# Moving a tile's transposes behind the next tile's matmuls in a transformer layer on eight cores

## The chip, the cores and the metric

The kernel runs on one Trainium2 chip, on all 8 cores. Each core computes one of the 8 sequences of the batch with all of the weights, and no core waits for another. The metric is device time in microseconds (us), that of the slowest core.

## The reference

One layer, in float32, for x of 8 x 2048 x 2048 (16 heads of 128):

```python
    def _L0_attn_ref(x, Wqkv, bqkv, Wo, bo):
        ...
        kqv = x @ Wqkv + bqkv
        ...
        attn = jax.nn.softmax(scores, axis=2)
        out = jnp.einsum('bnkq,bknh->bqnh', attn, v)
        out = out.reshape(b, s, NUM_HEADS * HEAD_SIZE)
        return out @ Wo + bo
    def _L0_ffn_ref(x, w_gate_up, w_proj):
        ...
        h = jax.nn.silu(gate) * up
        hn = rms_norm(h)
        wq_p = ternary_quant(w_proj)
        return jnp.einsum('bsh,dh->bsd', hn, wq_p)
    x = L0_attn_x
    x = x + _layernorm(_L0_attn_ref(_layernorm(x, axis=-1), L0_attn_Wqkv, L0_attn_bqkv, L0_attn_Wo, L0_attn_bo), axis=-1)
    x = x + _layernorm(_L0_ffn_ref(_layernorm(x, axis=-1), L0_ffn_w_gate_up, L0_ffn_w_proj), axis=-1)
```

The change lies between the last two lines: the projection `out @ Wo + bo`, its layer norm, the addition to x (called x1 below), the second layer norm, and a transposition that brings the normalised x1 into the layout that the feed-forward part reads.

## The kernel before

The program is a row of stages. Each ends with a flush: the first instruction of every engine in a stage waits for all engines and queues of the stage before. The stages are: layer norm and transposition of x; the V projection (L385); attention head by head; the stage of this change (lines 603 to 684, called the seam below); quantisation of the feed-forward weights together with the gate and up matmuls (L891, L897); the projection down (L1038) with the last norm.

The seam works on 16 tiles `ti` of 128 tokens. The weights `wo_sb` are loaded once, before the first tile. For each tile, in the order in which the program lists it:

- L632, SyncE's queue (SP): `acb` is loaded, the attention output of this tile, 0.5 MB in pieces of 256 bytes. There are two buffers, so tile ti may overwrite what the matmuls of tile ti-2 have read.
- L638, TensorE (PE): 64 matmuls of 128x512 into `ps_wo`, which is four PSUM banks and exists once. L645: 4 matmuls that add the bias.
- L649, ScalarE (ACT): copies `ps_wo` into `wo_t`, which exists once.
- `ln_stats` (L296 to L317): sum on VectorE (DVE), sum of squares on ACT, a few operations on single columns, square root on ACT.
- L654, SP: loads the tile of x into `xt3` (one buffer, 1 MB). L657 and L660, DVE: normalise `wo_t`, add x, giving `x1t`. L663, ACT's queue: stores x1.
- `ln_stats` once more, now of `x1t`. L668, DVE: the normalised tile in bf16, `lnt3` (two buffers).
- L676, PE: 16 transposes of `lnt3` into `pt3` (two banks). L682, DVE: two copies of `pt3` into `ln3fm`, which the next stage reads.

Each engine runs its instructions in the order of the program. A small class, `Builder`, derives the waits from the names that an operation reads and writes, and emits one wait on a semaphore (L151) for each operation that it depends on and that is not yet known to be done. TensorE doesn't wait for itself. The load of `acb` depends on all 64 matmuls that read the buffer last, so SP executes a wait for each of them ahead of L632.

In the order before, the transposes of tile ti stand on PE between the matmuls of tile ti and those of tile ti+1.

Of the kernel before, what the change touches and what calls it, by code (L numbers as in the profile page):

```python
# [7 lines left out]
F32 = mybir.dt.float32  # L8
BF16 = mybir.dt.bfloat16
AF = mybir.ActivationFunctionType  # L10
ALU = mybir.AluOpType
# [3 lines left out]
D = 2048  # L15
# [3 lines left out]
NT = S // 128  # L19
# [175 lines left out]
def build_nc(dump=()):  # L195
    nc = bass.Bass("TRN2", target_bir_lowering=False)
# [24 lines left out]
    with contextlib.ExitStack() as ctx:  # L221
        ident_b = ctx.enter_context(nc.sbuf_tensor("ident_b", [128, 128], BF16))
# [15 lines left out]
        b = Builder(nc, ctx)  # L238
# [15 lines left out]
        for t, key in ((ident_b, "idb"), (ident_f, "idf")):  # L254
            b.op("gpsimd", lambda g, t=t: g.memset(t[:], 0.0), writes=(key,))
            b.op("gpsimd", aff(t, ALU.not_equal, 1.0, 0, [[-1, 128]], 1),
                 reads=(key,), writes=(key,))
# [32 lines left out]
        def ln_stats(xap, xkey, scr, scrkey, width, par=0):  # L290
            o = par * 8
            def c(i):
                return stat[:, o + i:o + i + 1]
            def k(i):
                return f"st{par}_{i}"
            b.op("vector", lambda v: v.reduce_sum(c(0), xap, axis=AX.X),  # L296
                 reads=(xkey,), writes=(k(0),))
            b.op("scalar", lambda s: s.activation(scr, xap, AF.Square,
                                                  accum_out=c(1)),
                 reads=(xkey,), writes=(scrkey, k(1)))  # L300
            b.op("vector", lambda v: v.tensor_scalar(c(2), c(0),
                                                     1.0 / width, None, ALU.mult),
                 reads=(k(0),), writes=(k(2),))
            b.op("vector", lambda v: v.tensor_scalar(c(3), c(1),
                                                     1.0 / width, None, ALU.mult),
                 reads=(k(1),), writes=(k(3),))
            b.op("vector", lambda v: v.tensor_tensor(c(4), c(2), c(2), ALU.mult),
                 reads=(k(2),), writes=(k(4),))
            b.op("vector", lambda v: v.tensor_tensor(c(5), c(3), c(4),
                                                     ALU.subtract),  # L310
                 reads=(k(3), k(4)), writes=(k(5),))
            b.op("vector", lambda v: v.tensor_scalar(c(5), c(5),
                                                     LN_EPS, None, ALU.add),
                 reads=(k(5),), writes=(k(5),))
            b.op("vector", lambda v: v.reciprocal(c(6), c(5)),
                 reads=(k(5),), writes=(k(6),))
            b.op("scalar", lambda s: s.activation(c(7), c(6), AF.Sqrt),  # L317
                 reads=(k(6),), writes=(k(7),))
            return c(2), c(7), (k(2), k(7))
# [82 lines left out]
        with contextlib.ExitStack() as s2:  # L402
# [31 lines left out]
            for n in range(NH):  # L434
                par = n % 2
# [170 lines left out]
        with contextlib.ExitStack() as s3:  # L606
            wo_sb = s3.enter_context(nc.sbuf_tensor("wo_sb", [128, ND * D], BF16))
            acb = [s3.enter_context(nc.sbuf_tensor(f"acb{i}", [128, D], BF16))
                   for i in range(2)]
            wo_t = s3.enter_context(nc.sbuf_tensor("wo_t", [128, D], F32))  # L610
            xt3 = s3.enter_context(nc.sbuf_tensor("xt3", [128, D], F32))
            x1t = s3.enter_context(nc.sbuf_tensor("x1t", [128, D], F32))
            lnt3 = [s3.enter_context(nc.sbuf_tensor(f"lnt3{i}", [128, D], BF16))
                    for i in range(2)]
            scr3 = s3.enter_context(nc.sbuf_tensor("scr3", [128, D], F32))
            sb_bor = s3.enter_context(nc.sbuf_tensor("sb_bor", [1, D], BF16))
            ps_wo = s3.enter_context(nc.psum_tensor("ps_wo", [128, D], F32))
            b.dmaop("gpsimd", lambda e: e.dma_start(out=sb_bor[:], in_=bo_d),
                    writes=("bor",))
            pt3 = [s3.enter_context(nc.psum_tensor(f"pt3{i}", [128, 1024], BF16))  # L620
                   for i in range(2)]
            for g4 in range(4):
                b.dmaop("gpsimd", lambda e, g4=g4:
                        e.dma_start(
                            out=wo_sb[:].rearrange("p (b c) -> p b c", c=D)[:, g4 * 4:(g4 + 1) * 4, :],
                            in_=_r3(wo_d)[:, g4 * 4:(g4 + 1) * 4, :]),
                        writes=(("wo_sb", g4),))
            for ti in range(NT):
                ab = acb[ti % 2]
                ak = f"acb{ti % 2}"  # L630
                b.dmaop("sync", lambda e, ti=ti, ab=ab:
                        e.dma_start(out=ab[:].rearrange("p (b c) -> p b c", c=128),  # L632
                                    in_=_r3(attn_d[:, ti * 128:(ti + 1) * 128])),
                        reads=("attn_d",), writes=(ak,))
                for ac in range(ND):
                    for dc in range(4):
                        b.op("tensor", lambda t, dc=dc, ac=ac, ab=ab:
                             t.matmul(ps_wo[:, dc * 512:(dc + 1) * 512],  # L638
                                      ab[:, ac * 128:(ac + 1) * 128],
                                      wo_sb[:, ac * D + dc * 512: ac * D + (dc + 1) * 512],  # L640
                                      start=(ac == 0), stop=False),
                             reads=(ak, ("wo_sb", ac // 4)), writes=(("ps_wo", dc),))
                for dc in range(4):
                    b.op("tensor", lambda t, dc=dc:
                         t.matmul(ps_wo[:, dc * 512:(dc + 1) * 512], ones_r1b[:],  # L645
                                  sb_bor[:, dc * 512:(dc + 1) * 512],
                                  start=False, stop=True),
                         reads=("o1b", "bor"), writes=(("ps_wo", dc),))
                b.op("scalar", lambda s: s.activation(wo_t[:], ps_wo[:],  # L649
                                                      AF.Identity),  # L650
                     reads=tuple(("ps_wo", c) for c in range(4)), writes=("wo_t",))
                m, inv, mk = ln_stats(wo_t[:], "wo_t", scr3[:], "scr3", D, par=ti % 2)
                b.dmaop("sync", lambda e, ti=ti:
                        e.dma_start(out=xt3[:], in_=x_d[ti * 128:(ti + 1) * 128, :]),  # L654
                        writes=("xt3",))
                b.op("vector", lambda v, m=m, inv=inv:
                     v.tensor_scalar(wo_t[:], wo_t[:], m, inv, ALU.subtract, ALU.mult),  # L657
                     reads=("wo_t",) + mk, writes=("wo_t",))
                b.op("vector", lambda v:
                     v.tensor_tensor(x1t[:], wo_t[:], xt3[:], ALU.add),  # L660
                     reads=("wo_t", "xt3"), writes=("x1t",))
                b.dmaop("scalar", lambda e, ti=ti:
                        e.dma_start(out=x1_d[ti * 128:(ti + 1) * 128, :], in_=x1t[:]),  # L663
                        reads=("x1t",), writes=("x1_d",))
                m3, inv3, mk3 = ln_stats(x1t[:], "x1t", scr3[:], "scr3", D, par=ti % 2)
                lt3, lt3k = lnt3[ti % 2], f"lnt3{ti % 2}"
                b.op("vector", lambda v, m3=m3, inv3=inv3, lt3=lt3:
                     v.tensor_scalar(lt3[:], x1t[:], m3, inv3, ALU.subtract, ALU.mult),  # L668
                     reads=("x1t",) + mk3, writes=(lt3k,))
                for half in range(2):  # L670
                    pb = pt3[half]
                    pk = f"pt3{half}"
                    for j in range(8):
                        dc = half * 8 + j
                        b.op("tensor", lambda t, dc=dc, pb=pb, j=j, lt3=lt3:
                             t.transpose(pb[:, j * 128:(j + 1) * 128],  # L676
                                         lt3[:, dc * 128:(dc + 1) * 128],
                                         ident_b[:]),
                             reads=(lt3k, "idb"), writes=(pk,))
                    dst = ln3fm_v[:, half * 8:half * 8 + 8, ti * 128:(ti + 1) * 128]  # L680
                    b.op("vector", lambda v, pb=pb, dst=dst:
                         v.tensor_copy(dst, pb[:].rearrange("p (b c) -> p b c", c=128)),  # L682
                         reads=(pk,), writes=("ln3fm",))
            b.flush()

        with contextlib.ExitStack() as s4:
# [398 lines left out]
```

How the kernel before makes its waits and increments, by code:

```python
            def body(engine, ops=ops, fl=fl, eng=eng):  # L135
                first = True
                for o in ops:
                    if first:
                        for sid, sem, val in barrier:
                            if val > 0 and fl.get(sid, 0) < val:
                                engine.wait_ge(sem, val)
                                fl[sid] = val
                        first = False
                    for kind, d in o.deps:
                        if kind == "e":
                            sem, sid, val = self.esem[d.eng], ("e", d.eng), d.inc_val
                        else:
                            lane, done, _ = d.dma_val
                            sem, sid, val = self.dsem[d.eng][lane], ("d", d.eng, lane), done
                        if fl.get(sid, 0) < val:
                            engine.wait_ge(sem, val)
                            fl[sid] = val
                    if o.dma:
                        lane, done, gate = o.dma_val
                        sid = ("d", eng, lane)
                        if gate > 0 and fl.get(sid, 0) < gate:
                            engine.wait_ge(self.dsem[eng][lane], gate)
                            fl[sid] = gate
                        o.emit(engine).then_inc(self.dsem[eng][lane], 16)
                    else:
                        ins = o.emit(engine)
                        if o.inc:
                            ins.then_inc(self.esem[eng], 1)
```

## Time and profile before

| | before |
|---|---|
| median of 2 runs | 6871.19 us |
| the two runs | 6779.03 and 6963.35 us |
| the profiled execution | 6766.98 us |
| span of its slowest core (core 1) | 6765.4 us |
| spans of the 8 cores | 6727.0 to 6765.4 us |
| PE busy, share of the span | 5002.3 us, 74% |
| DVE busy | 3478.7 us, 51% |
| the seam, first matmul to last copy | about 2637.8 to 3209.9 us |

The span is the time from the first to the last instruction of a core, and the profiled execution's own time is 1.6 us longer than it. Rows of the trace give start and duration in us from the span's start. "Idle before" is the time for which the engine had nothing to do ahead of an instruction, with what ended that time. PE's clock has two levels, 1.2 and 2.4 GHz, and the profile gives the granted one as a share of 2.4 GHz.

### The profile page before, as it was taken

Reading aid. Unit: us, or ns where it says so; the run is one execution under the profiler, and the core shown is the slowest. Engines: PE = TensorE matmul, PEld = TensorE weight load, DVE = VectorE, ACT = ScalarE, POOL = GpSimd, SP = SyncE. Lnnn points to the kernel's source line nnn. Section 1 sums busy time; section 2 is a strip of 40 time slices with the busy share of each in tenths; the row PEclk is TensorE's granted clock in tenths of the full one; section 3 lists DMA queues with packets and bytes.
Section 4 is the critical chain, followed back from the end, with each engine's and each line's share of the span. In section 5 each row is a group of like instructions: output and inputs, shape, how many; then the busy total and the mean of one; then the engine's idle time right before and its main releaser. Section 6 shows DMA issues by size and latency. Waiting matters only on the chain.

```text
span 6765.4 us, 70513 instructions; the slowest of 8 cores (6727.0 to 6765.4 us)
## 1 busy us (share of the span) xinstructions
PE 5002.3 (74%) x20273; PEld 1999.6 (30%) x20273; DVE 3478.7 (51%) x3734; ACT 1306.5 (19%) x1206; POOL 1184.5 (18%) x514
## 2 busy tenths in 40 slices
PE   2986666666665664555488888888888888799799
PEld 1431121112111211222133333333333333344344
DVE  5123333333333332333688888888898986000233
ACT  2012222222222221111122222222222221000000
POOL 0000000000000000000343343434444442000010
PEclk9986676667666765777799999999999999899899
DMA  4210110001000103222444445454544442643765
GB/s 117 33 14 11 14 13 10 11 11 17 10 11 11 17 4 81 78 78 66 59 63 75 66 67 74 63 78 63 78 63 75 67 72 42 173 98 83 223 171 150
DMA packets 460749, 424.02 MB, mean 63 GB/s; under 512 B 370256, under 2 KB 386640, under 8 KB 450128
## 3 DMA queue, kind: packets, MB, share of 16 engines
q0 software_dynamic: 369088, 218.13, 22.1%
q1 hardware_dynamic: 84080, 158.38, 7.8%
q10 hardware_dynamic: 7200, 42.99, 1.6%
q8 instruction: 170, 2.79, 0.2%
q14 instruction: 211, 1.73, 0.1%
HBM read 436.25 MB, written 117.44 MB: 82 GB/s over the span
## 4 chain that ended last, share of the span: by engine, by line
PE 57%; DVE 23%; issue 9%; ACT 7%; DMA 2%; SPq 2%; DVEq 1%; ACTq 0%; POOL 0%; another core or an unknown queue 0%; POOLq 0%
PE ps_f L1038 12%; PE ps_g L891 8%; PE ps_u L897 8%; PE ps_s L452 4%; ACT ptb L589 4%; PE ps_wo L638 4%; DVE s L800 4%; PE pv L385 3%; PE ps_a L452 3%; DVE rden_b L540 3%; PE ps_s L529 3%; DVE den_sb L533 3%; PE ps_s L576 3%; DVE cp L809 3%; DVE aw L813 2%
## 5 line engine op out<-in xcount | busy, mean ns | idle before, releaser
L891 PE MATMUL ps_g<-ln3fm,wgq 128*128 128x512 bf16 x4096 | 1579.9, 386 | 0.0
L897 PE MATMUL ps_u<-ln3fm,wuq 128*128 128x512 bf16 x4096 | 1577.3, 385 | 0.0
L1038 PE MATMUL ps_f<-wph,hcb 128*128 128x512 bf16 x4096 | 899.0, 383 | 94.1 <-DMA wph<-s_wpq 64.9
L533 DVE TENSOR_TENSOR den_sb<-ps_s,den_sb 1x512 f32<-1x512 f32 (+3 forms) x640 | 382.8, 598 | 592.5 <-PE ps_s L529 548.2
L1038 PEld LDWEIGHTS ps_f<-wph,hcb 128*128 128x128 bf16 x4096 | 402.8, 99 | 589.9 <-issue 117.4
L897 PEld LDWEIGHTS ps_u<-ln3fm,wuq 128*128 128x128 bf16 x4096 | 406.4, 99 | 496.5 <-issue 33.0
L891 PEld LDWEIGHTS ps_g<-ln3fm,wgq 128*128 128x128 bf16 x4096 | 406.1, 99 | 495.5 <-issue 32.2
L800 DVE TENSOR_SCALAR s<-ps_bq 128x512 bf16<-128x512 f32 x744 | 497.2, 681 | 39.8 <-DVE s L800 0.5
L529 PE MATMUL ps_s<-ptb,ones_col 128*1 128x512 bf16 (+3 forms) x640 | 239.1, 488 | 374.2 <-ACT ptb L589 374.2
L817 DVE TENSOR_TENSOR cp<-cp,aw 128x2048 bf16<-128x2048 bf16 x186 | 455.3, 2448 | 20.1 <-DVE aw L813 0.9
L589 ACT ACTIVATE ptb<-ps_s,bias_col 128x2048 bf16<-128x2048 f32 (+15 forms) x256 | 298.9, 1168 | 858.1 <-PE ps_s L576 686.9
L826 POOL TENSOR_TENSOR wgq<-cp,s 128x2048 bf16<-128x2048 bf16 x62 | 296.4, 4781 | 947.0 <-PE ps_g L891 947.0
L1047 DVE TENSOR_SCALAR ffn_t<-ps_f,inv_col 128x512 f32<-128x512 f32 x64 | 48.0, 751 | 803.7 <-PE ps_f L1038 800.3
L903 ACT ACTIVATE sg<-ps_g 128x512 bf16<-128x512 f32 x256 | 145.0, 591 | 1208.2 <-PE ps_g L891 1032.0
L496 POOL MEMSET den_sb<- 1x2048 f32 x16 | 28.7, 1794 | 1904.0 <-DVE rden_b L540 1904.0
L795 PE MATMUL ps_bq<-aw,bdiag 128*128 128x512 bf16 x744 | 230.9, 392 | 165.0 <-ACT aw L723 104.4
L576 PE MATMUL ps_s<-q_sb,k_sb 128*128 128x512 bf16 (+3 forms) x640 | 287.0, 524 | 77.4 <-DVE den_sb L533 76.5
L826 POOL TENSOR_TENSOR wpq<-cp,s 128x2048 bf16<-128x2048 bf16 x62 | 251.4, 4055 | 369.1 <-DVE cp L817 369.1
L906 DVE TENSOR_TENSOR h_buf<-sg,ps_u 128x512 bf16<-128x512 bf16 x256 | 174.2, 680 | 253.5 <-ACT sg L903 205.0
L544 PE MATMUL ps_s<-rden_b,ones_r1f 1*128 1x512 f32 x128 | 130.7, 1122 | 221.9 <-DVE rden_b L540 221.9
L638 PE MATMUL ps_wo<-wo_sb,acb 128*128 128x512 bf16 x1024 | 257.5, 418 | 44.2 <-DMA wo_sb<-wo 44.2
L477 DVE TENSOR_REDUCE cbuf<-ps_s 1x1 f32<-1x2048 f32 x16 | 36.5, 2279 | 475.6 <-PE ps_s L472 475.6
(159 smaller groups left out, 5505.5 us busy)
## 6 DMA issues: line engine op xcount, KB each, us to landing
hcb<-s_h POOLq DMA_DIRECT2D x32, 2048.0 KB, 18.7
xt<-x SPq DMA_DIRECT2D x32, 1024.0 KB, 7.4
wg<-w1t POOLq DMA_DIRECT2D x64, 512.0 KB, 9.8
wu<-w1t POOLq DMA_DIRECT2D x64, 512.0 KB, 12.5
wp<-wpt POOLq DMA_DIRECT2D x64, 512.0 KB, 13.8
s_h<-h_buf SPq DMA_DIRECT2D x64, 512.0 KB, 5.4
wph<-s_wpq SPq DMA_DIRECT2D x16, 2048.0 KB, 27.1
s_wpq<-wpq SPq DMA_DIRECT2D x62, 512.0 KB, 3.0
```

Of the source, the lines that this page charges most:

```text
L452: t.matmul(P[:, tc * 512:(tc + 1) * 512], wb[:, dc * 128:(dc + 1) * 128], ln1fm_v[:, dc, tc * 512:(tc + 1) * 512], start=(dc == 0), stop=( ...
L529: t.matmul(ps_s[0:1, a:a + w], ones_col[:], pb[:, a:a + w], start=True, stop=True),
L533: v.tensor_tensor(den_sb[:, a:a + w], ps_s[0:1, a:a + w], den_sb[:, a:a + w], ALU.add),
L576: t.matmul(ps_s[:, a:a + w], k_sb[:, j * 128:(j + 1) * 128], q_sb[:, a:a + w], start=True, stop=True),
L589: s.activation(pb[:, t0:], ps_s[:, t0:], AF.Exp, bias=bias_col[:], scale=1.0),
L638: t.matmul(ps_wo[:, dc * 512:(dc + 1) * 512], ab[:, ac * 128:(ac + 1) * 128], wo_sb[:, ac * D + dc * 512: ac * D + (dc + 1) * 512], start= ...
L800: v.tensor_single_scalar(S1[:, c * 512:(c + 1) * 512], ps_bq[:, bank * 512:(bank + 1) * 512], 1e-8, ALU.max),
L817: v.tensor_tensor(C[:], C[:], A[:], ALU.subtract),
L826: gp.tensor_tensor(out[:], C[:], S1[:], ALU.mult),
L891: t.matmul(pg[:], wgqb[:, dc * 128:(dc + 1) * 128], ln3fm_v[:, dc, tc * 512:(tc + 1) * 512], start=(dc == 0), stop=(dc == ND - 1)),
L897: t.matmul(pu[:], wuqb[:, dc * 128:(dc + 1) * 128], ln3fm_v[:, dc, tc * 512:(tc + 1) * 512], start=(dc == 0), stop=(dc == ND - 1)),
L1038: t.matmul(pb[:], hb[:, hc * 128:(hc + 1) * 128], wph[:, hc * 1024 + dc * 512: hc * 1024 + (dc + 1) * 512], start=(hc == 0), stop=(hc == N ...
```

## The change

`wo_t` gets a second buffer, and the transposes of a tile with their two copies go into a function that is called one tile later: behind the matmuls of tile ti, and ahead of the copy of `ps_wo` in the program's order, the transposes of tile ti-1 are issued. Those of the last tile follow after the loop. The work is the same: 16 x 16 transposes and 16 x 2 copies. The loads, the stores, the norms and their order among themselves stay.

```diff
-            wo_t = s3.enter_context(nc.sbuf_tensor("wo_t", [128, D], F32))
+            wo_t = [s3.enter_context(nc.sbuf_tensor(f"wo_t{i}", [128, D], F32))
+                    for i in range(2)]
...
+                def emit_tr3(ti):
+                    lt3, lt3k = lnt3[ti % 2], f"lnt3{ti % 2}"
+                    for half in range(2):
+                        pb = pt3[half]
+                        pk = f"pt3{half}"
+                        for j in range(8):
+                            dc = half * 8 + j
+                            b.op("tensor", lambda t, dc=dc, pb=pb, j=j, lt3=lt3:
+                                 t.transpose(pb[:, j * 128:(j + 1) * 128],
+                                             lt3[:, dc * 128:(dc + 1) * 128],
+                                             ident_b[:]),
+                                 reads=(lt3k, "idb"), writes=(pk,))
+                        dst = ln3fm_v[:, half * 8:half * 8 + 8,
+                                      ti * 128:(ti + 1) * 128]
+                        b.op("vector", lambda v, pb=pb, dst=dst:
+                             v.tensor_copy(dst,
+                                           pb[:].rearrange("p (b c) -> p b c", c=128)),
+                             reads=(pk,), writes=("ln3fm",))
+
+                if ti > 0:
+                    emit_tr3(ti - 1)
+                wt3, wt3k = wo_t[ti % 2], f"wo_t{ti % 2}"
-                b.op("scalar", lambda s: s.activation(wo_t[:], ps_wo[:],
-                                                      AF.Identity),
-                     reads=tuple(("ps_wo", c) for c in range(4)), writes=("wo_t",))
+                b.op("scalar", lambda s, wt3=wt3: s.activation(wt3[:], ps_wo[:],
+                                                               AF.Identity),
+                     reads=tuple(("ps_wo", c) for c in range(4)), writes=(wt3k,))
...
-                for half in range(2):
-                    pb = pt3[half]
-                    pk = f"pt3{half}"
-                    for j in range(8):
...
+            emit_tr3(NT - 1)
             b.flush()
```

## Rows read from the trace of the kernel before

**Rows 1.** Waits between 2697 and 3191: who waited for whom, total, times, longest
```profile
PE pt L676 <- DVE lnt L668: 220.7, 14, 16.3
```
**Rows 2.** Timeline of one tile: start, us, engine, line, operation, count, idle before
```profile
2932.40 1.35 DVE L668 TENSOR_SCALAR lnt<-x1t,stat 128x2048 bf16<-128x2048 f32 x1 [0.46 <-ACT stat L317]
...
2933.89 1.86 PE L676 MATMUL pt<-ident_b,lnt 128*128 128x128 bf16 x16 [15.63 <-DVE lnt L668]
...
2935.55 15.82 PE L638 MATMUL ps_wo<-wo_sb,acb 128*128 128x512 bf16 x64
2935.93 0.69 DVE L682 COPY ln3fm<-pt 128x1024 bf16<-128x1024 bf16 x1 [0.23 <-PE pt L676]
...
2951.30 1.03 PE L645 MATMUL ps_wo<-sb_bor,ones_r1b 1*128 1x512 bf16 x4
2952.43 1.88 ACT L649 ACTIVATE wo_t<-ps_wo 128x2048 f32<-128x2048 f32 x1 [20.14 <-PE ps_wo L645]
...
2954.41 2.29 DVE L296 TENSOR_REDUCE stat<-wo_t 128x1 f32<-128x2048 f32 x1 [17.79 <-ACT wo_t L649]
...
2962.38 0.34 SPq L654 DMA_DIRECT2D xt<-x  x1
...
2965.99 0.37 SPq L632 DMA_DIRECT2D acb<-s_attn  x1
...
2966.76 1.34 DVE L668 TENSOR_SCALAR lnt<-x1t,stat 128x2048 bf16<-128x2048 f32 x1 [0.46 <-ACT stat L317]
...
2968.25 1.86 PE L676 MATMUL pt<-ident_b,lnt 128*128 128x128 bf16 x16 [15.92 <-DVE lnt L668]
```
**Rows 3.** Chain that ended last: start, us, what; 64 matmuls of a head, of the seam's last tile
```profile
445.27 13.83 PE ps_a L452 x64
...
3174.63 15.64 PE ps_wo L638 x64
```
**Rows 4.** Stretches: length, busy (count) of PE, PEld, DVE, ACT, POOL; granted clock, DMA share, GB/s
```profile
2637.00:2680.00 43.00, 23.37 (x68) 8.13 (x68) 0.00 (x0) 0.67 (x1) 0.00 (x0) 0.70 0.84 154
2697.00:3191.00 494.00, 273.27 (x1253) 127.80 (x1251) 179.54 (x268) 88.03 (x98) 0.00 (x0) 0.75 0.24 75
2713.00:2731.40 18.40, 2.77 (x21) 2.06 (x22) 12.03 (x18) 6.29 (x7) 0.00 (x0) 0.62 0.33 119
445.00:459.00 14.00, 14.00 (x66) 6.17 (x63) 0.00 (x0) 5.16 (x3) 0.00 (x0) 1.00 0.00 1
3436.00:3440.00 4.00, 2.94 (x8) 0.99 (x8) 3.79 (x7) 0.00 (x0) 2.96 (x4) 0.70 0.74 216
3400.00:5700.00 2300.00, 2009.54 (x8703) 846.37 (x8702) 2032.36 (x1741) 571.04 (x479) 939.25 (x355) 0.97 0.45 69
```
**Rows 5.** Timeline of PE in the stage after the seam: a pause
```profile
3435.93 0.38 PE L850 MATMUL ps_q<-h2b,ones_col 128*1 128x512 bf16 x1 [1.80 <-DVE sumh L855]
```
**Rows 6.** SP's waits at L151 from 2962 to 2967: count, duration in ns, first, last
```profile
L151 SPq EVENT_SEMAPHORE  x66: 17/17/17, 2962.3 to 2965.9; - x66
```
**Rows 7.** Issue to landing, min/median/max: acb (L632), then xt3 (L654)
```profile
DMA to landing us min/median/max: 5.2/6.5/54.6
...
DMA to landing us min/median/max: 7.3/7.8/14.9
```
**Rows 8.** Timeline of the first tile's end and of the last tile's
```profile
2678.21 1.03 PE L645 MATMUL ps_wo<-sb_bor,ones_r1b 1*128 1x512 bf16 x4
2679.33 1.28 ACT L649 ACT_TABLE_LOAD   x1 [66.95 <-PE ps_wo L645]
2680.62 1.88 ACT L649 ACTIVATE wo_t<-ps_wo 128x2048 f32<-128x2048 f32 x1
...
2694.47 0.38 SPq L632 DMA_DIRECT2D acb<-s_attn  x1
...
3190.20 1.03 PE L645 MATMUL ps_wo<-sb_bor,ones_r1b 1*128 1x512 bf16 x4
...
3209.19 0.69 DVE L682 COPY ln3fm<-pt 128x1024 bf16<-128x1024 bf16 x1 [0.23 <-PE pt L676]
```

More of the change, by code:

```diff
@@ L648, in build_nc @@
                          reads=("o1b", "bor"), writes=(("ps_wo", dc),))
-                b.op("scalar", lambda s: s.activation(wo_t[:], ps_wo[:],
-                                                      AF.Identity),
-                     reads=tuple(("ps_wo", c) for c in range(4)), writes=("wo_t",))
-                m, inv, mk = ln_stats(wo_t[:], "wo_t", scr3[:], "scr3", D, par=ti % 2)
+                def emit_tr3(ti):
[22 more added lines that the diff above has]
+                     reads=tuple(("ps_wo", c) for c in range(4)), writes=(wt3k,))
+                m, inv, mk = ln_stats(wt3[:], wt3k, scr3[:], "scr3", D, par=ti % 2)
                 b.dmaop("sync", lambda e, ti=ti:
@@ L655, in build_nc @@
                         writes=("xt3",))
[L656 to L661, printed above, removed]
+                b.op("vector", lambda v, m=m, inv=inv, wt3=wt3:
+                     v.tensor_scalar(wt3[:], wt3[:], m, inv, ALU.subtract, ALU.mult),
+                     reads=(wt3k,) + mk, writes=(wt3k,))
+                b.op("vector", lambda v, wt3=wt3:
+                     v.tensor_tensor(x1t[:], wt3[:], xt3[:], ALU.add),
+                     reads=(wt3k, "xt3"), writes=("x1t",))
                 b.dmaop("scalar", lambda e, ti=ti:
@@ L669, in build_nc @@
                      reads=("x1t",) + mk3, writes=(lt3k,))
-                for half in range(2):
-                    pb = pt3[half]
-                    pk = f"pt3{half}"
-                    for j in range(8):
[L674 to L683, printed above, removed]
+            emit_tr3(NT - 1)
             b.flush()
```

## The prediction

> **What bounds the kernel now.** I read first who waited for whom in the seam. PE's transposes (L676) wait 220.7 us for `lnt3` (L668) in 14 tiles, 15.8 us each [rows 1]. The timeline of one tile says why [rows 2]: the matmuls end with the bias at 2951.30 + 1.03 = 2952.33, ACT's copy of `ps_wo` starts 0.10 us later, and from there norm, addition and second norm run until `lnt3` ends at 2966.76 + 1.34 = 2968.10. Only then come the transposes, at 2968.25, and behind them in PE's order the next tile's matmuls. So for 15.8 us of each tile PE does nothing, and in the matmuls DVE and ACT do nothing but the two copies of `pt3`. The seam is one serial chain: 1.86 of transposes, 15.6 of matmuls [rows 3], 1.03 of bias, 0.10, then 15.67 from copy to `lnt3`, 0.15, together 34.4. The last bias matmul ends at 2679.24 in the first tile and at 3191.23 in the last [rows 8]: 511.99 us for 15 steps, 34.13 each. PE is granted 0.75 of its clock over the seam, and 0.62 in a pause between tiles [rows 4]; the matmuls, which take 13.83 us for 64 of the same shape at a clock of 1.00 [rows 3, 4], take 15.6 here since each burst starts at 1.2 GHz.
>
> **The change part by part.**
>
> *The second `wo_t`.* It takes away a wait of ACT's copy for the addition of the tile before. That addition ends at about 2962.3, the next copy in ACT's order comes at the earliest after the second square root near 2966.7 [rows 2]. So I cost it at nothing, in either direction: even with one buffer the wait would be over.
>
> *The transposes, one tile later.* PE now runs matmuls(k), transposes(k-1), matmuls(k+1). What matmuls(k+1) still wait for is ACT's copy(k), since `ps_wo` exists once, and their `acb`. No work is removed. Three loops remain, and the longest sets the step.
>
> Loop 1, PE and ACT's copy: 64 matmuls, 13.83 (all at 2.4 GHz) to 15.64 (a start at 1.2 GHz) [rows 3]; bias 1.03, 0.10 to the copy, 1.88, and 0.10 again to whoever it releases [rows 2]. Sum 16.94 to 18.75. The transposes (1.86 at 1.2 GHz, not more) stand beside the 2.08 of the copy and cost nothing; without that cover they would cost their 1.86.
>
> Loop 2, DVE: from the first sum, at 2954.41, to the end of `lnt3`, 13.69; 0.15 to the transposes; from their start at 2933.89 to the end of the second copy of `pt3`, 2935.93 + 0.69, 2.73 [rows 2]. Sum 16.57, with 0.1 for the handover 16.6. These two copies now stand in DVE's queue ahead of the sum over the next `wo_t`: when the transposes start at the end of the matmuls, the sum starts up to 2.73 - 2.08 = 0.65 late, and with faster transposes less; I take 0.4, from 0 to 0.7. `lnt3` is then ready 2.08 + 0.4 + 13.69 + 0.15 = 16.3 us after its tile's matmuls ended. That is before the end of the next tile's matmuls under loop 1, but by only 0.6 us where that loop is shortest.
>
> Loop 3, the load of `acb`. In SP's queue the load for tile k+2 stands behind the load of x for tile k+1, which waits for the addition of tile k. Behind that load SP executes 66 waits in 3.6 us [rows 6], one for each matmul that read the buffer, though all are long over. So `acb`(k+2) is issued at 2965.99, 13.56 us after copy(k) started [rows 2], and lands 6.5 us later in the median [rows 7]. Before, that was hidden: 2965.99 + 6.5 is 2972.5, and it is needed a full tile later. After the change this becomes the thing that is late next. From the start of copy(k): 13.56 + 0.4 (the late sum) + 6.5, then matmuls(k+2), 13.83 to 15.64, 1.03 and 0.10 to copy(k+2): 35.4 to 37.2 for two tiles, with 0.65 in place of 0.4 at the upper end 37.5. That is 17.7 to 18.75 a tile. With the shortest landing, 5.2, it is 17.1; with the longest load of such a kind that stands in these rows outside the first tile's, 14.9 for xt3 [rows 7], and the clock halfway, 22.4.
>
> Of the clock the rows say: a pause of 1.80 us in the next stage [rows 5] is followed by a stretch at 0.70 [rows 4], yet that stage has 0.97 over 2300 us. The new pause is 2.08 us plus up to 1.5 for a late `acb`, with the transposes in it. I take a start at 1.2 GHz in half of the tiles: loop 1 gives 17.85, loop 3 gives 18.2, and the step is 18.2 us.
>
> One rule speaks against this. The Trainium skill, TensorE: Matmul & The Clock Gate, section A second HAM failure mode: psum-queue depth-cycling, says that short pauses of TensorE between groups of matmuls make its clock fall back, and that each burst then pays for warming up again. By it every tile would keep the 15.64 and the step would be 18.75; by the row with 0.97 it would be 17.7. It is the first rival below.
>
> *The ends.* The first copy has a table load ahead of it and ends at 2682.50 [rows 8]. matmuls(1) then run from 2682.6 instead of 2697.7; their `acb` is long there. They start cold and end 15.64 + 1.03 later, at 2699.3: 20.0 for the first step. `acb`(2), issued at 2694.47 as before [rows 8], lands at 2701.0, and loop 3 is in force from there. Behind the last matmuls 3209.88 - 3191.23 = 18.65 us remain as now, plus up to 0.65 for the copies ahead of the sum; I take 0.4. The stage after begins with a wait for all engines and merely shifts.
>
> *The sum.* Before 511.99; after 20.0 + 14 x 18.2 + 0.4 = 275.2; saved 237 us. Against the profiled execution, 6766.98, that is 6530. The faster of the two runs shown, 6779.03, lies 12 us above the profiled one, and their median, 6871, 104 above. I predict 6540, with the smaller of the two put on.
>
> **The rivals.**
>
> *Every tile starts at 1.2 GHz.* For it: the pause row and the 0.62 [rows 4, 5]. Against it: 0.97 with many such pauses. Step 18.75: 8 us less saved, 6548.
>
> *The landing gets slower.* The three transfers of a tile come in half the time: the seam's DMA share of 0.24 and 75 GB/s [rows 4] would become 0.45 and 140. For it: the 14.9 of xt3. Against it: the next stage runs at a share of 0.45 throughout [rows 4], and the order of the three stays. Step up to 22.4: 59 us less saved, 6599.
>
> *The wait on DVE's chain does not go away.* That would be so if `lnt3`(k-1) were later than the end of matmuls(k); they would then stand in front of matmuls(k+1) as they do now. Loop 2 would have to double from 16.6 to over 30, by ACT or DVE slowed by the matmuls beside them. Against it: in the next stage DVE is busy 2032 of 2300 us beside dense matmuls [rows 4]. Between 25.5 and 34 a step the time is 6644 to 6767, within 2%.
>
> *Slower than before.* The one place where a step can exceed 34.1 is loop 3: each us of landing costs half a us a tile, 7 us in all. With the clock halfway, 0.4 + 13.56 + 14.74 + 1.13 = 29.8 and the landing make two tiles. It decides against the change from a landing of 40 us on, where the step is 35.1 and eats up what the first step and the ends save. One landing took 54.6 [rows 7]: the step would be 42.2, the time 6767 + 99 + 12 = 6878. But that load was issued with those of the weights, at a DMA share of 0.84 [rows 4]. Over 2% slower would want some 60 us.
>
> **How the numbers follow.** The likeliest case, steps of 16.9 to 18.5, has 0.60 and its own range is 6520 to 6550: 14 x 1.3 = 18 us below 6540 and 14 x 0.3 = 4 above it, and some 5 for the spread of runs. Every tile cold: 0.20. A slower landing: 0.12. No real gain: 0.05. Slower: 0.03, a third of it by over 2%. The range reaches from 6510 (loop 1 alone, 16.94, on the profiled execution: 6512) to 6640. The upper end takes in the landing's bound and runs that spread as the two before: 6530 + 104 = 6634. A change of about 2%, 135 us, is what can be told from none; that needs a step below 25.5. Faster by over 2%: 0.92, within 2%: 0.07, slower by over 2%: 0.01.
>
> **What would show it.** Starts of the bias matmuls about 18.2 apart. PE's wait for `lnt3` near nothing. PE's first matmul of a tile released by the landing of `acb`, 0 to 2 us behind copy's end: then loop 3 is right; released by ACT's copy instead: loop 1. The granted clock of the seam above 0.85: the clock's part is right; bursts of 15.6 in all tiles: the first rival. `acb` landing in 5 to 8 us: the second is wrong. The transposes in 0.9 to 1.9 us right behind the bias. The prediction fails if L668 still releases PE late, or if another stage moves by more than some 15 us.

## The result, and the profile after

The changed kernel is faster: the ratio of its time to that of the kernel before is 0.9669, with a 95% interval of 0.9653 to 0.9686. On the 6767 us of the profiled execution before that is 224 us saved (212 to 235); forecast were 237. The medians over all runs, 6927.37 us before (10 runs, 6763 to 7040) and 6682.31 us after (11 runs, 6539 to 6848), hold executions in which one die's cores were granted a lower clock and took longer, which the ratio leaves out. The median after, 6682, lies above my range of 6510 to 6640.

The rows below are of a further profiled execution of the changed kernel, of 6554 us (first run of the experiments, `after_again`). They are from core 2 where nothing else is said. Line numbers moved: the transposes are L658 now, `lnt3` L691, the load of `acb` L633, the matmuls L639, the bias L646, ACT's copy L672.

The waits in the seam: who waited for whom, total, times, longest.

```profile
PE ps_wo L639 <- DMA acb<-s_attn: 16.5, 7, 3.3
PE pt L658 <- DVE lnt L691: 14.9, 1, 14.9
PE ps_wo L639 <- ACT wo_t L672: 10.3, 6, 3.4
PE ps_wo L639 <- ACT scr L298: 6.4, 2, 3.3
```

PE's wait for `lnt3`, 220.7 us in 14 tiles before [rows 1], is left once, at the last tile, where nothing can cover it. In its place PE waits for `acb` in every second tile. (The two waits put down to `scr` are of this kind too: ACT had its copy done by then.) The timeline of two tiles, start and duration in us, with the lines between these left out:

```profile
2688.48 1.03 PE L646 MATMUL ps_wo<-sb_bor,ones_r1b 1*128 1x512 bf16 x4
2689.45 1.07 PE L658 MATMUL pt<-ident_b,lnt 128*128 128x128 bf16 x16
2689.61 1.88 ACT L672 ACTIVATE wo_t<-ps_wo 128x2048 f32<-128x2048 f32 x1 [5.65 <-PE ps_wo L646]
2690.17 1.49 DVE L665 COPY ln3fm<-pt 128x1024 bf16<-128x1024 bf16 x2 [4.76 <-PE pt L658]
2691.59 2.29 DVE L296 TENSOR_REDUCE stat<-wo_t 128x1 f32<-128x2048 f32 x1
2691.85 13.76 PE L639 MATMUL ps_wo<-wo_sb,acb 128*128 128x512 bf16 x62 [1.33 <-ACT wo_t L672]
2699.56 0.34 SPq L677 DMA_DIRECT2D xt<-x  x1
2703.18 0.37 SPq L633 DMA_DIRECT2D acb<-s_attn  x1
2703.67 1.34 DVE L691 TENSOR_SCALAR lnt<-x1t,stat 128x2048 bf16<-128x2048 f32 x1 [0.46 <-ACT stat L317]
2705.54 1.03 PE L646 MATMUL ps_wo<-sb_bor,ones_r1b 1*128 1x512 bf16 x4
2706.50 1.07 PE L658 MATMUL pt<-ident_b,lnt 128*128 128x128 bf16 x16
...
2710.74 15.66 PE L639 MATMUL ps_wo<-wo_sb,acb 128*128 128x512 bf16 x63 [3.17 <-ACT scr L298]
...
2726.33 1.03 PE L646 MATMUL ps_wo<-sb_bor,ones_r1b 1*128 1x512 bf16 x4
```

The transposes now stand right behind the bias and take 1.07 instead of 1.86 [rows 2], since they find PE at 2.4 GHz. From one bias to the next it is 17.06, then 20.79 us, and so on in turn. The short step is PE and ACT's copy alone: the matmuls begin 1.33 after the transposes and run 13.76 for 62 (a record or two of matmuls is missing in each burst, here the first). The long step has a pause of 3.17, ended by the landing of `acb`, and its matmuls then take 15.66 for 63, the time of a burst that starts at 1.2 GHz [rows 3]. The ends of the seam:

```profile
2667.69 1.03 PE L646 MATMUL ps_wo<-sb_bor,ones_r1b 1*128 1x512 bf16 x4
...
2949.01 1.03 PE L646 MATMUL ps_wo<-sb_bor,ones_r1b 1*128 1x512 bf16 x4
...
2968.01 0.69 DVE L665 COPY ln3fm<-pt 128x1024 bf16<-128x1024 bf16 x1 [0.23 <-PE pt L658]
```

The 15 steps take 2949.01 - 2667.69 = 281.3 us here, on the eight cores 281 to 293, 287 in the mean; before it was 511.99 [rows 8], on all cores 511.6 to 513.1. Behind the last bias 18.66 us follow, as before. So the seam gives 225 us, all that the kernel gained. From the seam's last copy to the end of its span a core takes 3545 us before and 3550 after in the mean of the eight, from 3534 to 3570: nothing behind the seam moved by more than that spread. The seam's first matmul starts at 2611 to 2638 us before and at 2616 to 2635 after, so nothing ahead of it moved either. Stretches (length, busy of PE, PEld, DVE, ACT, POOL, granted clock, DMA share, GB/s):

```profile
2668.00:2950.00 282.00, 247.97 (x1227) 112.73 (x1248) 188.77 (x283) 95.64 (x106) 0.00 (x0) 0.95 0.45 139
```

PE is busy for 248 of 282 us against 273 of 494, its clock is 0.95 instead of 0.75, and the DMA share is 0.45 instead of 0.24 [rows 4].

### The profile page after: what moved, and what is told of

Same layout as the page of the kernel before. It is cut to its first block, busy times and chain, and to the rows that moved or that the text cites. A ratio compares the mean times of both kernels' runs of the same rounds, so it can differ in the third digit from the quotient of the medians.

```text
span 6726.3 us, 70513 instructions; the slowest of 8 cores (6557.8 to 6726.3 us)
## 1 busy us (share of the span) xinstructions
PE 5155.4 (77%) x20273; PEld 2025.8 (30%) x20273; DVE 3461.8 (51%) x3734; ACT 1306.1 (19%) x1206; POOL 1185.6 (18%) x514
## 4 chain that ended last, share of the span: by engine, by line
PE 59%; DVE 20%; issue 9%; ACT 7%; DMA 3%; SPq 2%; DVEq 1%; ACTq 0%; POOL 0%; another core or an unknown queue 0%; POOLq 0%
PE ps_f L1048 15%; PE ps_g L901 9%; PE ps_u L907 8%; PE ps_s L452 4%; ACT ptb L589 4%; DVE s L810 4%; PE pv L385 3%; PE ps_a L452 3%; DVE rden_b L540 3%; PE ps_wo L639 3%; DVE den_sb L533 3%; PE ps_s L529 3%; PE ps_s L576 3%; DVE cp L819 3%; PE ps_s L544 2%
## 5 line engine op out<-in xcount | busy, mean ns | idle before, releaser
L1048 PE MATMUL ps_f<-wph,hcb 128*128 128x512 bf16 x4096 | 1083.9, 438 | 87.9 <-DMA hcb<-s_h 51.5
L1048 PEld LDWEIGHTS ps_f<-wph,hcb 128*128 128x128 bf16 x4096 | 445.7, 109 | 725.6 <-issue 725.6
L639 PE MATMUL ps_wo<-wo_sb,acb 128*128 128x512 bf16 x1024 | 245.6, 404 | 83.9 <-DMA wo_sb<-wo 48.5
```

Source lines behind the costliest of these rows:

```text
L639: t.matmul(ps_wo[:, dc * 512:(dc + 1) * 512], ab[:, ac * 128:(ac + 1) * 128], wo_sb[:, ac * D + dc * 512: ac * D + (dc + 1) * 512], start= ...
L1048: t.matmul(pb[:], hb[:, hc * 128:(hc + 1) * 128], wph[:, hc * 1024 + dc * 512: hc * 1024 + (dc + 1) * 512], start=(hc == 0), stop=(hc == N ...
```

## The experiments

The theory ahead of the first four: the long step comes from `acb`, which stands behind the load of x in SP's queue (loop 3 of the prediction). Its rivals: the clock makes the long steps whatever ends the pause; or the transfers share the DMA engines, and `acb` lands late wherever it is issued. Of three kernels below (two waits, the later store, the kernel before with `acb` first) only the steps of the seam are read, core by core, and no time; their runs took 6710 and 6815, 6752 to 6844 and 7010 to 7077 us.

**The changed kernel again.** Its profile stands above.

> The changed kernel once more, for a profile in which no core is disturbed and for the time beside the kernels below. All theories: 6530 to 6560 us, ratio to the kernel before 0.965 to 0.969, 15 steps of the seam in 282 to 287 us instead of 512, alternately 17.1 and 20 to 21 us.

The two runs in the ratio took 6540.73 and 6554.07 us; the interval of this set's ratio (0.9603, 0.9466 to 0.974) holds the 0.9669. The steps alternate on every core. The 15 take 281 to 293 us, on three cores more than the 287 that I expected at most.

**The load of acb first.**

```diff
-                b.dmaop("sync", lambda e, ti=ti, ab=ab:
-                        e.dma_start(out=ab[:].rearrange("p (b c) -> p b c", c=128),
-                                    in_=_r3(attn_d[:, ti * 128:(ti + 1) * 128])),
-                        reads=("attn_d",), writes=(ak,))
+                if ti == 0:
+                    load_acb(0)
...
+                if ti + 1 < NT:
+                    load_acb(ti + 1)
                 b.dmaop("sync", lambda e, ti=ti:
                         e.dma_start(out=xt3[:], in_=x_d[ti * 128:(ti + 1) * 128, :]),
                         writes=("xt3",))
```

> Only the place of one load is changed: acb of tile k+1 is issued on SP ahead of the load of x for tile k instead of behind it. Theory (loop 3, the queue): every second tile waits for acb, which stands behind a load that waits for DVE's addition; without that all steps are 17.1, the 15 steps take 257 to 260 us, some 26 less than the changed kernel, and the time is 6505 to 6530. Rival (the clock): the long steps come from PE's pauses and the clock that falls in them, whatever ends the pause: the steps stay at 18.7 to 18.9 in the mean, a gain of under 5 us. Rival (the landing): acb lands late since three transfers share the DMA engines; moved, it collides with others and x lands late: gain under 10 us and a new wait of DVE's addition L690 or so for x.

All 14 later steps are 17.06 on all eight cores (but one of 17.33 on each), and the 15 take 259.1 to 260.0 us. One tile of it, core 2, and the stretch of 13:

```profile
2713.24 1.03 PE L651 MATMUL ps_wo<-sb_bor,ones_r1b 1*128 1x512 bf16 x4
2713.40 0.36 SPq L631 DMA_DIRECT2D acb<-s_attn  x1
2714.21 1.07 PE L663 MATMUL pt<-ident_b,lnt 128*128 128x128 bf16 x16
...
2716.39 13.97 PE L644 MATMUL ps_wo<-wo_sb,acb 128*128 128x512 bf16 x63 [1.12 <-ACT wo_t L677]
...
2724.59 0.34 SPq L684 DMA_DIRECT2D xt<-x  x1
...
2730.30 1.03 PE L651 MATMUL ps_wo<-sb_bor,ones_r1b 1*128 1x512 bf16 x4
...
2700.00:2930.00 230.00, 213.16 (x1111) 99.55 (x1130) 171.57 (x257) 83.46 (x95) 0.00 (x0) 1.00 0.46 148
```

`acb` for the tile after next is now issued as soon as the last matmul that reads the buffer is done, 11 us ahead of the next load of x, and what releases the matmuls is ACT's copy. The clock is 1.00 throughout, although PE still pauses for 1.12 us between the transposes and the matmuls of each tile. So the cold bursts hang on the wait for `acb` too, and the rival of the clock falls. The rival of the landing falls for this place of the load: `acb` lands 5.0 us after its issue, x in 8.1, and DVE's addition waits for neither. Its shortest run took 6512.67 us; its ratio to the kernel before stands below.

**Two waits instead of 66 ahead of acb's load.**

```diff
-                             reads=(ak, ("wo_sb", ac // 4)), writes=(("ps_wo", dc),))
+                             reads=(("wo_sb", ac // 4),) + (
+                                 (ak,) if (ac, dc) in ((0, 0), (ND - 1, 3)) else ()),
+                             writes=(("ps_wo", dc),))
```

> The changed kernel in which only the first and the last matmul of a tile name acb as read, so that SP executes 2 waits instead of 64 to 66 ahead of the load of acb; PE works in order, so the last one covers the others. Theory (loop 3): acb is issued some 3.2 us earlier, the wait of 2 to 3.4 us in every second tile goes, and steps are 17.1 to 17.6: the 15 steps take 257 to 265 us. Rival (the clock): steps stay at 18.7 to 18.9. Rival (the landing): acb, issued right behind the load of x, lands as late as before, since the engines work through both in turn: steps of 18.3 to 18.9.

Core 2's timeline, and below it, from issue to landing, x and then `acb` (min/median/max):

```profile
2802.68 0.33 SPq L679 DMA_DIRECT2D xt<-x  x1
2802.74 0.33 ACTq L688 DMA_DIRECT2D s_x<-x1t  x1
2803.22 0.37 SPq L633 DMA_DIRECT2D acb<-s_attn  x1
...
2813.78 15.66 PE L639 MATMUL ps_wo<-wo_sb,acb 128*128 128x512 bf16 x63 [3.08 <-ACT scr L298]
...
DMA to landing us min/median/max: 7.2/7.6/10.8
...
DMA to landing us min/median/max: 4.4/9.9/58.2
```

The load is issued 0.54 us behind that of x instead of 3.62, and lands 9.9 us later in the median instead of 6.8. The matmuls start 11.1 us after the issue of x; in the changed kernel it was 2710.74 - 2699.56 = 11.2. The steps stay at 18.5 to 18.8 in the mean on cores 0 to 5, whose granted clock in the seam is 0.95 or 0.96, as in the changed kernel (6 and 7, at 0.80 and with steps of 20.5, are left out). So my theory falls in this part: the 66 waits [rows 6] are real, but they cost nothing. The trace's records of single packets say why. On core 2, in the median of 14 tiles, the first packet of `acb` starts 6.7 us after the issue of x here and 7.0 us in the changed kernel, about when the last packets of x start, which stands ahead of it in the same queue (6.3 and 6.8 us).

**One wo_t.**

```diff
-                wt3, wt3k = wo_t[ti % 2], f"wo_t{ti % 2}"
+                wt3, wt3k = wo_t[0], "wo_t0"
```

> The changed kernel with one buffer wo_t instead of two. Theory: the second buffer was worth nothing, since ACT reaches the copy of ps_wo only after the norm that follows the addition: 15 steps in 282 to 287 us, as in the changed kernel. Rival (the buffer is what lets tiles overlap): the copy waits for the addition of the tile before, and steps grow to over 20 us.

283 to 290 us for the 15 steps, and 6542.73 us in its one run: as the changed kernel. The second buffer is worth nothing, and the whole gain is the order on PE.

**The store of x1 later**, on top of the two waits, to tell what holds `acb`: the rate of the engines for three transfers at once, or the load of x ahead of it in the same queue.

```diff
-                b.dmaop("scalar", lambda e, ti=ti:
-                        e.dma_start(out=x1_d[ti * 128:(ti + 1) * 128, :], in_=x1t[:]),
-                        reads=("x1t",), writes=("x1_d",))
                 m3, inv3, mk3 = ln_stats(x1t[:], "x1t", scr3[:], "scr3", D, par=ti % 2)
+                b.dmaop("scalar", lambda e, ti=ti:
+                        e.dma_start(out=x1_d[ti * 128:(ti + 1) * 128, :], in_=x1t[:]),
+                        reads=("x1t",), writes=("x1_d",))
```

> The kernel with 2 waits ahead of acb's load, in which the store of x1 is issued behind the second norm's square root, some 4 us later, so that acb is queued behind the load of x alone. The run with few waits showed acb issued 3.1 us earlier and landing 3.1 us later after its issue, 11.0 us after the load of x was issued, as with all waits. Theory (the engines' rate): what holds acb is the 2.5 MB of the three transfers, moved at some 225 GB/s; with the store out of its way 1.5 MB take 6.7 to 8 us, acb is there in time, and steps are 17.1 to 17.5. Rival (the queue's order alone: acb waits until the load of x in the same queue has landed, whatever the store does): x lands after some 8 us and acb 3 after it, 11 again: steps of 18.5 to 18.9.

Core 2, with the same two landings, x and then `acb`:

```profile
2762.39 0.33 SPq L679 DMA_DIRECT2D xt<-x  x1
2762.92 0.37 SPq L633 DMA_DIRECT2D acb<-s_attn  x1
2766.23 0.33 ACTq L689 DMA_DIRECT2D s_x<-x1t  x1
...
DMA to landing us min/median/max: 4.9/5.4/13.0
...
DMA to landing us min/median/max: 4.6/7.3/60.0
```

`acb`, still behind x in its queue, lands 7.3 us after its issue, 7.8 after that of x, and the later steps of core 2 are 17.06 (but for 17.13 and 17.33). Nothing of the queue was changed but the 1 MB of the store. So the rival falls as I had put it, with x landing in 8 us whatever the store does: x lands in 5.4 us in the median, with the store beside it in 7.6. But the order of the queue, which I had set against the rate, is there as well: the first packet of `acb` again starts only when the last ones of x do, 4.0 and 4.4 us after x's issue. Both act, one upon the other. The store, from another queue, takes a share of the engines and makes x slower, and `acb` waits in its queue for x. Of cores 0 to 3, which have a granted clock of 0.97 or more in the seam (the others 0.79 to 0.90), the other three have one step of 21 to 24 us each, on core 0 with a wait of 6.0 for `acb`; what made those landings late stays open.

**The kernel before with acb first.**

> The kernel before with acb's load ahead of the load of x, nothing else. Theory: there the load was hidden behind the norms, so the 15 steps of the seam stay at 511 to 513 us. Rival (transfers beside DVE, ACT or PE slow them, whatever waits): over 3 us of difference in the 15 steps.

On cores 4 to 7, whose granted clock in the seam is 0.75 as before, the 15 steps take 511.7 to 513.2 us, as before (the other four, at 0.66 to 0.68, are left out). There the load was hidden; it takes the change to make its place matter.

**The load of acb first, again, and a version bank by bank.** In the second one ACT copies a bank of `ps_wo` while PE fills the next:

```diff
-                for ac in range(ND):
-                    for dc in range(4):
+                for dc in range(4):
+                    for ac in range(ND):
...
+                for c in range(4):
+                    b.op("scalar", lambda s, wt3=wt3, c=c:
+                         s.activation(wt3[:, c * 512:(c + 1) * 512],
+                                      ps_wo[:, c * 512:(c + 1) * 512], AF.Identity),
+                         reads=(("ps_wo", c),), writes=(wt3k,))
```

The first tile keeps the old order, as its weights are still landing.

> The kernel with acb's load first once more, for its time: steps of 17.08 at 2.4 GHz throughout make the seam 25 us shorter than the changed kernel. Expected 6510 to 6530 and a ratio of 0.962 to 0.966 to the kernel before.

> acb's load first, and from the second tile on the matmuls fill one bank of ps_wo after the other (bias included) and ACT copies each bank by itself, so that only the last copy, 0.6 us, stands behind the matmuls. Theory: loop 1 falls from 17.06 to 14.7 + 1.1 for the transposes = 15.8, and the loop over DVE (13.69 of norms, 0.15, some 2.2 for the transposes and their copies) becomes the bound: steps of 16.0 to 16.6, the 15 steps in 243 to 252 us, 6500 to 6520. Rival (ACT: four copies with their fixed cost, queued behind the second square root, end later than one copy): steps stay at 17.0 or grow. Rival (weights: each of acb's 16 blocks is now loaded into PE four times, far apart): no change expected from it, since every matmul loads its weights before too.

With the load first: 0.9629 of the kernel before (0.9599 to 0.9659), and the three runs in this ratio took 6507 to 6522 us. Bank by bank: 0.9615 (0.959 to 0.964), three runs of 6493 to 6507. Its 14 later steps are 16.40 on every core (but one of 16.25 on three). The stretch on core 2:

```profile
2700.00:2900.00 200.00, 200.00 (x1023) 87.54 (x1022) 154.12 (x236) 80.61 (x121) 0.00 (x0) 1.00 0.48 156
```

PE is busy in all of it, at 2.4 GHz, while DVE is busy for 154 of the 200 us: the step is as expected, but the bound is not DVE's loop as I had said; PE itself has no pause left. In the seam this version is 39 us ahead of the changed kernel (247 to 248 us for the 15 steps against 287). Both versions are far ahead of the kernel before. In time, the intervals of the two overlap, and that of the load first touches that of the changed kernel (0.9653 to 0.9686), while that of bank by bank lies below it. In the seam the three are apart: 287, 260 and 248 us.

## Why the prediction was right in its mechanism and wrong in its range

**The wait that goes** was right: transposes one tile later take the norms off PE's path, the step falls from 34.13 to about half, and only the last tile's 14.9 us stay.

**The second wo_t at nothing**: right, shown by the run with one.

**Loop 1**, 16.94 at 2.4 GHz: measured 17.06. **Loop 2** was never the bound, as argued; the late sum, for which I took 0.4, is nothing: the transposes take 1.07, so DVE is through its two copies in time, and the sum starts at 2691.59, 0.10 after ACT's copy ends, as before.

**Loop 3** was named as the thing that is late next, and it is: without it (load of `acb` first) all steps are 17.06. The place in the queue was right, but one term on the path was wrong. I put the 3.6 us of SP's 66 waits there; taking them away changed no step. What holds `acb` is the load of x ahead of it in the queue, and the store of x1, in flight beside x, makes that longer; with all three the matmuls start 11 us after the issue of x. That the sum came out near all the same was luck, as 3.6 + 6.5 stood for it.

**The step**, 18.2, was too short; it is 19.0 in the mean of the cores. The terms for two tiles, by the timeline above, with my own in brackets: 13.57 from ACT's copy to the issue (13.56), 0 for the late sum (0.4), 7.56 to the first matmul (6.5), 15.66 of matmuls (14.74), 1.13 for bias and handover (1.13): 37.9 against 36.3. Two terms were too small, and by about as much, the landing by 1.1 and the clock by 0.9. Of the clock I took a cold start in half of the tiles, as if it fell on them by chance. It falls on the half that waits for `acb`, all but two of the 56 such bursts on the eight cores, and on no other, and only those tiles count in loop 3. 14 x 0.8 = 11 us, and that is nearly all of the difference between the 237 forecast and the 225 of the seam.

**The first rival**, every tile cold, gives nearly the measured step, 18.75, and is wrong all the same: the tiles that don't wait run at 2.4 GHz. The rule of the Trainium skill that stood beside it (TensorE: Matmul & The Clock Gate, A second HAM failure mode: psum-queue depth-cycling) agrees with the trace where the wait for `acb` lengthens the pause, and not for the pause that ACT's copy leaves, 1.12 us, with which the clock stays at 1.00. **A slower landing** was half right: from its issue `acb` landed little later than before (medians of 6.8 to 7.6 on the eight cores against 6.4 to 7.0), far from the 14.9 of the rival, but it was the term that decided. The wait on DVE's chain and the slower case did not come.

**The range** failed, in its last step, its upper end of 6634, rounded to 6640. Against the profiled execution the sum was 6530, and the five shortest of the 11 runs took 6539 to 6558, about where 6540 lies. But the other six took 6682 to 6848, and so the median is 6682, 152 above the sum. For the upper end I had added 104 us, the distance of the median of two runs, 6779 and 6963, from the profiled one. But these two runs were 12 and 196 us above it, and a median of several can lie anywhere between. Over its ten runs the kernel before has a median of 6927, 160 above the profiled execution. With 196 the end would have been 6726, and 6682 inside. Two runs that lie 2.7% apart say that the time has such a spread; half of it is no bound.

## What to carry to other kernels

Where an in-order engine waits for a long chain on others, look for the instructions behind the waiting one that need nothing of the chain, and move the waiting ones behind them; then work out the remaining loops, for the next bound comes at once. When a step is halved, a transfer that was hidden must be timed again from what releases it, with everything in flight beside it: its place in a queue, and what is issued with it, can be worth more than the number of waits ahead of it. A pause that lets the clock fall should be priced on the loop on which it falls, not as a mean over all.

## What the runs showed of the hardware

Waits on a semaphore that is long past cost SP about 50 ns each (3.6 us for 66), and here they were free, behind a transfer. Two transfers from two queues slowed each other: on core 2 the packets of x started from 0.97 to 6.28 us after its issue with the store beside it, and from 0.96 to 4.43 us without (two waits, and the store later). The Trainium skill says (Trainium Kernel Development and Optimization, Key Constraints) that the queues share the same 16 engines and interleave, and these runs agree. Two transfers in one queue went one behind the other: the first packet of `acb` started 6.7 and 7.0 us after the issue of x, whether `acb` was issued 0.5 or some 4 us behind it. And PE's clock stayed at 1.00 over 230 us with a pause of 1.12 us in every 17 (once of 1.40), whereas the waits for `acb` in the changed kernel, pauses of 2.1 to 4.5 us on the eight cores, were all followed by a burst at 15.2 us or more, but for two, of 2.6 and 2.8 us, behind which it took 13.9.
